# A six-layer stack on one core: the last tile of the down product with its low half in free rows, the first copy of rows made earlier, and new orders of work

### What is the reference?

```python
for i in range(6):
    x = attn_layer(shift_tokens(x), Wqkv[i], q_scale[i], k_scale[i], Wo[i]) + x   # 16 heads of 64, windows of 64
    x = ffn_layer(shift_tokens(x), ln_g[i], ln_b[i], W1[i], b1[i], W2[i], b2[i]) + x

def ffn_layer(x, g, bln, W1, b1, W2, b2):
    ...
    hg = xn @ W1 + b1
    a, gate = jnp.split(hg, 2, -1)                # 682 hidden columns each
    return a * gelu(gate) @ W2 + b2
```

### What was edited?

Three things are changed. The low half of the last hidden tile (62 rows) is written into rows 64 to 125 of the tile that holds the high half, and the weights of that tile are repeated in these rows, so its product is two matmuls for each half of the tokens in place of three. The first copy into `ycur` is made by the attention phase, which now owns it with the other constants. The cyclic lists of all four engines are new, and a unit of a pair of heads may lie more than one step back.

```diff
 # PE_SLOTS (from the end of the first long slot on; old)
-    [("weigh values", 0, 6), ("scores", 0, 3), ("turn probs", 0, 5), ("v", 0, 1), ("w2", 0, 3),
-     ("weigh values", 0, 5), ("scores", 0, 2), ("turn probs", 0, 4), ("wo", 2, 2), ("w2_last", 0, 3), ("v", 1, 1),
-     ("wo", 3, 2), ("tr", 5, 1), ("v", 2, 1), ("v", 3, 1), ("xt", 0, 0), ("turn probs", 0, 3),
-     ("weigh values", 0, 4), ("scores", 0, 1), ("tr", 6, 1), ("tr", 7, 1), ("qk", 0, 0), ("weigh values", 0, 3),
-     ("scores", 0, 0)],
-    [("xnt", 0, 2)],
-    [("qk", 1, 0), ("turn probs", 0, 4), ("wo", 0, 1), ("qk", 2, 0), ("weigh values", 0, 4), ("scores", 0, 1),
 # new
+    [("qk", 7, 1), ("weigh values", 0, 6), ("scores", 0, 3), ("v", 0, 1), ("turn probs", 0, 5), ("w2", 0, 3),
+     ("scores", 0, 2), ("weigh values", 0, 5), ("turn probs", 0, 4), ("wo", 2, 2), ("w2_last", 0, 3), ("wo", 3, 2),
+     ("v", 1, 1), ("tr", 5, 1), ("v", 2, 1), ("v", 3, 1), ("xt", 0, 0), ("tr", 6, 1), ("weigh values", 0, 4),
+     ("scores", 0, 1), ("turn probs", 0, 3), ("tr", 7, 1), ("qk", 0, 0), ("turn probs", 0, 2),
+     ("weigh values", 0, 3), ("xnt", 0, 2), ("qk", 1, 0)],
+    [("scores", 0, 1), ("weigh values", 0, 3), ("wo", 0, 1), ("qk", 2, 0), ("turn probs", 0, 2), ("tr", 0, 0),
...
 # the product of the last tile
+                    if last:
+                        a, cols = hh[0:MIXED, i % 2, j, t * P:(t + 1) * P], slice(OFFS[u] + j * DIM, OFFS[u] + (j + 1) * DIM)
+                        pe.matmul(bank_[:, t * DIM:(t + 1) * DIM], a, wh[0:MIXED, cols], start=False, stop=False,
+                                  skip_group_check=True)
+                        mm = pe.matmul(bank_[:, t * DIM:(t + 1) * DIM], a, wl[0:MIXED, cols], start=False, stop=True,
+                                       skip_group_check=True)
+                        continue
...
         def low_hidden(m, i):
             dve.wait_ge(hh_ready, 3 * m + i + 1)
-            ve.tensor_tensor(hl[0:FP, i % 2], hid[0:FP, 2 * i:2 * i + 2, :], hh[0:FP, i % 2].bitcast(F32),
+            if i < 2:
...
+            ve.tensor_tensor(hl[0:FP, 0, 0], hid[0:FP, FT - 2, :], hh[0:FP, 0, 0].bitcast(F32), ALU.subtract)
+            ve.tensor_tensor(hh[HALF:MIXED, 0, 1], hid[0:REST, FT - 1, :], hh[0:REST, 0, 1].bitcast(F32),
                              ALU.subtract).then_inc(hl_ready, 1)
...
 # xt on PE, the copy in the stack, and the copy in the attention phase
-                pe.wait_ge(ycur_in, 16 * (m + 1))
+                if later(m):
+                    pe.wait_ge(ycur_in, 16 * m)
...
-            if on(n):
+            if on(n) and later(n):
...
+                sp.wait_ge(y_normed, 1)
+                settle(sp)
+                sp.dma_start(ycur[:].rearrange("p t d -> p (t d)"), y_of(0)).then_inc(next_in, 16)
         if first:
-            sp.wait_ge(next_in, 16 * 3)
+            sp.wait_ge(next_in, 16 * 4)
...
 # packing of the down weights
+            if 2 * i + j == FT - 1:
+                out[:, HALF:MIXED, o:o + DIM] = w2[:, FT - 1, :REST]
```

More of the change, by code:

```diff
@@ L53 @@
 PE_SLOTS = [
-    [("qk", 4, 1)],
-    [("up", 0, 3), ("tr", 2, 1), ("weigh values", 0, 5), ("scores", 0, 2), ("tr", 3, 1), ("turn probs", 0, 4),
-     ("qk", 5, 1), ("up", 1, 3), ("tr", 4, 1), ("scores", 0, 1), ("weigh values", 0, 4)],
-    [],
-    [("turn probs", 0, 5), ("qk", 6, 1), ("up", 2, 3), ("qk", 7, 1)],
-    [("weigh values", 0, 6), ("scores", 0, 3), ("turn probs", 0, 5), ("v", 0, 1), ("w2", 0, 3),
-     ("weigh values", 0, 5), ("scores", 0, 2), ("turn probs", 0, 4), ("wo", 2, 2), ("w2_last", 0, 3), ("v", 1, 1),
-     ("wo", 3, 2), ("tr", 5, 1), ("v", 2, 1), ("v", 3, 1), ("xt", 0, 0), ("turn probs", 0, 3),
-     ("weigh values", 0, 4), ("scores", 0, 1), ("tr", 6, 1), ("tr", 7, 1), ("qk", 0, 0), ("weigh values", 0, 3),
-     ("scores", 0, 0)],
-    [("xnt", 0, 2)],
-    [("qk", 1, 0), ("turn probs", 0, 4), ("wo", 0, 1), ("qk", 2, 0), ("weigh values", 0, 4), ("scores", 0, 1),
-     ("tr", 0, 0), ("turn probs", 0, 3), ("qk", 3, 0), ("weigh values", 0, 3), ("gate", 0, 2), ("gate", 1, 2),
-     ("turn probs", 0, 2), ("gate", 2, 2), ("tr", 1, 0), ("scores", 0, 0)],
-    [("wo", 1, 1)],
+    [],
+    [("turn probs", 0, 5)],
+    [("gate", 2, 3)],
+    [("tr", 1, 1), ("scores", 0, 5), ("wo", 1, 2), ("qk", 4, 1), ("up", 0, 3), ("tr", 2, 1), ("weigh values", 0, 7),
+     ("scores", 0, 4), ("turn probs", 0, 6), ("tr", 3, 1), ("qk", 5, 1), ("up", 1, 3), ("tr", 4, 1),
+     ("scores", 0, 3), ("weigh values", 0, 6), ("qk", 6, 1), ("turn probs", 0, 5), ("up", 2, 3)],
+    [("qk", 7, 1), ("weigh values", 0, 6), ("scores", 0, 3), ("v", 0, 1), ("turn probs", 0, 5), ("w2", 0, 3),
[4 more added lines that the diff above has]
+    [("scores", 0, 1), ("weigh values", 0, 3), ("wo", 0, 1), ("qk", 2, 0), ("turn probs", 0, 2), ("tr", 0, 0),
+     ("scores", 0, 0)],
+    [("weigh values", 0, 3), ("qk", 3, 0), ("gate", 0, 2)],
+    [("gate", 1, 2)],
 ]
@@ L71 @@
     [],
[L72 to L84, removed]
-    [],
-    [("low outputs", 0, 5)],
+    [("invert", 0, 7), ("xt", 0, 1), ("low outputs", 0, 9), ("mask", 0, 6), ("norm rows", 0, 3), ("qk", 0, 1),
+     ("invert", 0, 6), ("low outputs", 0, 8), ("xnt", 0, 3), ("mask", 0, 5), ("qk", 1, 1), ("wo", 0, 2),
+     ("low outputs", 0, 7), ("invert", 0, 5), ("low rows", 0, 3), ("qk", 2, 1), ("mask", 0, 4), ("qk", 3, 1),
+     ("gate", 0, 3), ("low outputs", 0, 6), ("gate", 1, 3), ("gate", 2, 3), ("mask", 0, 3), ("invert", 0, 4),
+     ("norm keys", 0, 1), ("wo", 1, 2), ("qk", 4, 1), ("up", 0, 3), ("invert", 0, 3), ("mask", 0, 2),
+     ("scale queries", 0, 1), ("low outputs", 0, 5), ("low hidden", 0, 3), ("qk", 5, 1), ("invert", 0, 2),
+     ("up", 1, 3), ("mask", 0, 1), ("low outputs", 0, 4), ("qk", 6, 1), ("up", 2, 3), ("low outputs", 0, 3),
+     ("invert", 0, 1), ("low hidden", 1, 3), ("mask", 0, 0), ("qk", 7, 1), ("low outputs", 0, 2)],
@@ L87 @@
+    [],
+    [("low hidden", 2, 3), ("mask", 0, 1)],
+    [("wo", 2, 2), ("add ffn", 0, 3)],
+    [],
+    [("wo", 3, 2), ("norm keys", 1, 1), ("invert", 0, 5), ("row stats", 0, 2)],
+    [("scale queries", 1, 1)],
 ]
 ACT_SLOTS = [
-    [("move turned", 0, 6), ("exponentials", 0, 4), ("high outputs", 0, 6), ("xnt", 0, 3), ("qk", 2, 1),
-     ("tr", 0, 1), ("move turned", 0, 5), ("high outputs", 0, 5), ("qk", 3, 1), ("exponentials", 0, 3),
-     ("move turned", 0, 4), ("tr", 1, 1), ("gelu", 0, 3), ("qk", 4, 1), ("exponentials", 0, 2)],
@@ L92 @@
[L92 to L101, removed]
+    [("v", 3, 2), ("high outputs", 0, 8), ("tr", 6, 2), ("move turned", 0, 7), ("tr", 7, 2), ("qk", 0, 1),
+     ("exponentials", 0, 5), ("high outputs", 0, 7), ("move turned", 0, 6), ("qk", 1, 1), ("xnt", 0, 3),
+     ("high outputs", 0, 6), ("exponentials", 0, 4), ("qk", 2, 1), ("move turned", 0, 5), ("tr", 0, 1), ("qk", 3, 1),
+     ("exponentials", 0, 3), ("high outputs", 0, 5), ("move turned", 0, 4), ("tr", 1, 1), ("gelu", 0, 3),
+     ("qk", 4, 1), ("exponentials", 0, 2), ("tr", 2, 1), ("high outputs", 0, 4), ("tr", 3, 1), ("move turned", 0, 3),
+     ("up", 0, 3)],
@@ L102 @@
+    [("qk", 5, 1), ("exponentials", 0, 2), ("tr", 4, 1), ("qk", 6, 1), ("move turned", 0, 3), ("high outputs", 0, 4)],
+    [("up", 1, 3)],
+    [],
+    [("exponentials", 0, 4), ("high outputs", 0, 6), ("qk", 7, 1), ("up", 2, 3), ("move turned", 0, 5), ("v", 0, 1),
+     ("high outputs", 0, 5), ("exponentials", 0, 3), ("exponentials", 0, 2), ("v", 1, 1), ("tr", 5, 1)],
+    [],
+    [("move turned", 0, 6), ("v", 2, 1)],
+    [("xt", 0, 0)],
 ]
 POOL_SLOTS = [
-    [((17, 18), 3, 0), ("rotate", 5, 1)],
+    [((4, 5), 1, 0), ("rotate", 6, 1), ((11, 12), 2, 0), ((17, 18), 3, 0), ("normalise", 0, 0)],
@@ L105 @@
     [],
[L106 to L117, removed]
+    [("rotate", 7, 1), ((12, 13), 2, 0), ("inverse norms", 1, 1), ("rope tables", 0, 0), ("normalise", 0, 1),
+     ("inverse deviation", 0, 2), ("normalise", 0, 0), ((5, 6), 1, 0)],
@@ new lines @@
+    [((0, 1), 0, 0), ((18, 19), 3, 0), ((19, 20), 3, 0)],
+    [((13, 14), 2, 0), ("rotate", 0, 0), ((6, 7), 1, 0), ("normalise", 0, 1), ((14, 15), 2, 0), ("rotate", 1, 0)],
+    [((20, 21), 3, 0), ((1, 2), 0, 0), ((7, 8), 1, 0), ((15, 16), 2, 0), ("rotate", 2, 0), ("normalise", 0, 1),
+     ("rotate", 3, 0)],
+    [("inverse norms", 0, 0), ("normalise", 0, 1), ("rotate", 4, 0), ((8, 9), 1, 0), ((21, 22), 3, 0),
+     ((16, 17), 2, 0), ((9, 10), 1, 0), ((2, 3), 0, 0), ("normalise", 0, 0), ((3, 4), 0, 0), ((22, 23), 3, 0)],
@@ L118 @@
+    [((23, 24), 3, 0), ("rotate", 5, 0), ("normalise", 0, 0), ((24, 25), 3, 0), ((10, 11), 1, 0)],
 ]
@@ L133, in stack_phase @@
     raw = sb("raw", [P, 2, 512])
-    rope_base, mask, ident, prm = consts
+    rope_base, mask, ident, prm, ycur = consts
     qk_tok = next_phase.rows
@@ L139, in stack_phase @@
     b2 = sb("b2", [P, DIM])
-    ycur = sb("ycur", [P, TILES, DIM])
     xth = sb("xth", [P, KD, SEQ + 1], F32R)
@@ L369, in w2_part @@
                     last = i == 2 and j == 1
+                    if last:
```

(28 more changed lines are left out.)

### Where does the old version spend its time?

How to read it: one execution, slowest core, us unless ns; L and a number is a source line. 1 busy time by engine, 2 the same in 40 slices (tenths; PEclk the granted TensorE clock), 3 DMA queues, 4 the chain that set the end, 5 groups by cost and what they waited for, 6 DMA issues and landing times. The chain is left out here.

```text
span 3362.8 us, 94088 instructions
## 1 busy us (share of the span) xinstructions
PE 3192.5 (95%) x29920; PEld 2730.7 (81%) x29920; DVE 2807.9 (84%) x8982; ACT 2510.4 (75%) x6927; POOL 2272.1 (68%) x2042
## 2 busy tenths in 40 slices
PE   7996899999999999999999999999999999879989
PEld 5774788888888888888888888888888888767769
DVE  6995788898888888888888888888888888669954
ACT  6884777777877777787778777777877787658952
POOL 6775665598656897657975579855799565456630
PEclk8998999999999999999999999999999999979999
DMA  2110000011000110000100001000011000010000
GB/s 70 55 37 28 9 5 9 14 32 45 10 9 4 36 41 20 6 7 30 41 26 5 8 23 42 29 9 8 16 42 35 8 4 5 28 42 23 14 4 23
DMA packets 36875, 75.81 MB, mean 23 GB/s; under 512 B 6096, under 2 KB 14112, under 8 KB 36736
## 3 DMA queue, kind: packets, MB, share of 16 engines
q0 software_dynamic: 12448, 41.96, 4.5%
q1 hardware_dynamic: 24288, 32.22, 2.9%
HBM read 54.25 MB, written 4.19 MB: 17 GB/s over the span
## 5 line engine op out<-in xcount | busy, mean ns | idle before, releaser
L678 ACT ACTIVATE probs<-probs,nbias,qsc 128x128 f32<-128x128 f32 x1536 | 740.5, 485 | 139.6 <-DVE nbias L464 138.8
L844 POOL TENSOR_TENSOR qk_tok<-qk_tok,rot_tmp 128x512 f32<-128x512 f32 x384 | 496.2, 1292 | 381.6 <-DVE rot_tmp L511 381.4
L837 POOL TENSOR_TENSOR probs<-probs,rinv 128x512 f32<-128x512 f32 x384 | 425.3, 1108 | 212.2 <-DVE rinv L448 212.2
L260 PE MATMUL ps_mm<-wh,xth 128*128 128x512 f32 x1152 | 484.5, 421 | 8.6 <-ACT v L707 3.4
L262 PE MATMUL ps_mm<-wh,xtl 128*128 128x512 f32 x1152 | 455.7, 396 | 0.0
L261 PE MATMUL ps_mm<-wl,xth 128*128 128x512 f32 x1152 | 455.0, 395 | 0.0
L458 DVE CUSTOM_DVE_ANT_0 probs<-ps_sim,mask 128x128 f32<-128x128 f32 x1536 | 351.5, 283 | 43.3 <-issue 22.4
L698 ACT ACTIVATE squares<-ps_mm 128x512 f32<-128x512 f32 x384 | 229.9, 599 | 127.5 <-PE ps_mm L262 110.6
L260 PE MATMUL ps_mm<-xnh,wh 128*124 128x256 f32 (+1 forms) x1056 | 305.8, 290 | 7.0 <-DVE xnl L559 3.3
L505 DVE TENSOR_TENSOR qk_tok<-ps_mm,rope 128x512 f32<-128x512 f32 x384 | 262.4, 683 | 52.0 <-ACT squares L698 44.2
L511 DVE TENSOR_TENSOR rot_tmp<-ps_mm,rope 128x256 f32<-128x256 f32 x768 | 286.3, 414 | 21.4 <-POOL qk_tok L844 21.4
(11 more groups left out here) (254 smaller groups left out, 10205.0 us busy)
## 6 DMA issues: line engine op xcount, KB each, us to landing
raw<-in_stack_w POOLq DMA_DIRECT2D x98, 256.0 KB, 3.0
ycur<-y SPq DMA_DIRECT2D x48, 256.0 KB, 2.3
raw<-in_stack_w POOLq DMA_DIRECT2D x20, 248.0 KB, 3.0
a_raw<-in_stack_w POOLq DMA_DIRECT2D x16, 256.0 KB, 3.0
shifted<-y SPq DMA_DIRECT2D x48, 56.0 KB, 1.9
c_raw_int<-in_ffn_w POOLq DMA_DIRECT2D x9, 256.0 KB, 3.0
y<-in_x SPq DMA_DIRECT2D x8, 256.0 KB, 2.8
a_c_in_tile<-in_ctx SPq DMA_DIRECT2D x8, 256.0 KB, 3.1
```

Of the source, the lines that this page charges most:

```text
L260: pe.matmul(out, lhs_h, rhs_h, start=start, stop=False, **kw)
L678: mm = sc.activation(probs[:, r % 2, c, :], probs[:, r % 2, c, :], ACT.Exp, bias=nbias[:, r, c:c + 1], scale=qsc[:, p, c:c + 1], accum_out ...
L837: gp.tensor_tensor(probs[:, r % 2], probs[:, r % 2], rinv[:, r, :].unsqueeze(2).broadcast_to([P, BLOCKS, P]), ALU.mult).then_inc(normed, 1)
L844: gp.tensor_tensor(qk_tok[:, which, t, :], qk_tok[:, which, t, :], rot_tmp[:], ALU.add).then_inc(qk_rotated, 1)
```

### What were the times without the change?

| what | value |
|---|---|
| median of 3 runs | 3370.4 us (3366.61 to 3371.17) |
| the profiled execution | 3364.5 us, span 3362.8 us |
| TensorE (PE) busy over the span | 3192.5 us, 95% |
| VectorE (DVE), ScalarE (ACT), GpSimd (POOL) busy | 84%, 75%, 68% |
| PE busy in 600 to 2600 us, five stretches of 400 us | 394.3, 394.5, 394.4, 394.4, 394.6 us |
| DVE, ACT, POOL busy in 1400 to 1800 us | 350.7, 312.1, 300.2 of 400 us |
| PE busy in 280 to 360 us, where the stack begins | 48.4 of 80 us |
| PE busy in 2900 to 3000 us, where it ends | 68.7 of 100 us, granted clock 0.78 |
| granted TensorE clock in 360 to 2900 us | 1.00 |

### Faster or slower?

The edit hardly moved the run time (-0.26%).

Over 22 runs of each kernel the changed one takes 3358.62 us (3348.73 to 3367.19) and the one before 3367.61 us (3360.19 to 3374.36). The ratio is 0.9974, with a 95% interval of 0.9967 to 0.9982: faster by 9.0 us, interval 6.1 to 11.1 us. The forecast was 3349 us, a gain of 21.4 us. The measured time lies in the range, but the gain is less than half of the forecast one.

What follows compares the result with a forecast made beforehand. The prediction took TensorE, 98.6% busy from 600 to 2600 us, to bound the kernel where the change acts. It summed 3370.4 - 11.3 - 3.5 - 7 = 3348.6 us and predicted 3349 us, range 3332 to 3361 us.

Steps and rivals of the forecast that it cites:

- 96 matmuls less: Last hidden tile's product, 48 steps: two 256-column matmuls fewer each, 0.117 us apiece, 11.3 us in all.
- new orders of work: Cyclic lists of the engines: TensorE's wait before the normalised rows mostly goes, up to 20 us; 7 us counted.
- an earlier copy: Start of the stack: the first turn no longer waits for its copy of rows, about 3.5 us gained.
- TensorE has no slack: TensorE, 600 to 2600 us, 98.6% busy: cannot hide the removed matmuls, so all 11.3 us should be seen.
- room for one more short instruction: VectorE, about 88% busy: the split subtraction adds one short instruction a step, which it has room for.
- the mean of 0.42 us: TensorE's mean wait before xnt, 15.6 us over 37 samples; v 1, some 1.4 us, placed ahead should mostly remove it.
- sharing it in a new order may bring waits: Three banks shared in a new order and moved pair units may bring waits; only 7 us counted for reordering.
- The rival, that the new lists double the waits (3389 us): VectorE or ScalarE late once more each step: 0.70 us a sample doubles, adding 34 us; slower by over 0.2%: 0.06.

### Why was the prediction right in sign and wrong in size?

**The main cause.** The forecast added 11.3 us for 96 matmuls less (two a step, 0.117 us each), 7 us for new orders of work and 3.5 us for an earlier copy. The copy alone gave 3.6 us. If it gave as much in the whole, the other two gave 5.4 us together in place of 18.3 us, and each of them alone gave nothing: 3369.9 us with the smaller tile alone and 3369.7 us with the new lists alone, against 3367.5 us. Two steps of the forecast failed. One is that TensorE has no slack, so that two matmuls less are seen in full: they are seen only if VectorE frees a shared PSUM bank in time. The other is the price of 7 us for the new orders, which by themselves had too little to remove. The forecast also took the two for independent, and they are not.

VectorE ended its read of that bank only 0.30 us before TensorE took the bank again. With the tile alone TensorE finishes the down product 0.234 us sooner, but VectorE's read of it does not come sooner, because it stands behind another read in VectorE's list: it begins 0.77 us behind the last down matmul in place of 0.54 us. The next product in that bank began 0.14 us behind the end of the read and lost 0.18 us in most steps and 0.22 to 0.24 us in the others. With the same tile and that one read moved ahead of the other in VectorE's list, the kernel took 3359.5 us against 3365.9 us. The same move without the tile gave nothing (3366.0 against 3365.9 us). So the tile's gain depends on the order of work.

The new lists also let it through. With the tile and the early copy on the old lists the kernel took 3364.5 us, with the new lists on top 3358.6 us. In the changed kernel the read of the bank begins 0.51 us behind the last down matmul and ends 0.34 us before the next use, which is not held:

```profile
1416.27 0.28 PE L371 MATMUL ps_mm<-wl,hh 126*128 126x256 f32 x1
...
1416.78 0.68 DVE L621 TENSOR_TENSOR y<-ps_mm,y 128x512 f32 x1
...
1417.80 0.40 PE L256 MATMUL ps_mm<-wh,xth 128*128 128x512 f32 x1
```

The profiles show the same in the steps. A step goes from the turn of one sample's rows to that of the next. The table has the 42 steps from the fourth turn in the stack to the forty-sixth:

| kernel | 42 steps, us |
|---|---|
| before; with only VectorE's read moved ahead; with the early copy alone | 2278.9; 2276.4; 2276.9 |
| new lists alone | 2275.3 |
| tile alone; tile and copy, old lists | 2276.3; 2276.4 |
| tile and VectorE's read moved ahead, old lists otherwise | 2269.4 |
| the whole change | 2267.9 |

The first row is the spread among kernels whose steps are the same; 1.8 us of the kernel before's own figure is one step of 57.3 us that takes 55.4 to 55.6 us each time it comes again.

**Two matmuls a step taken out, 11.3 us, all of it to be seen: right as a price, wrong as a gain.** The distance of 0.117 us between matmuls holds. On the old lists nothing of it was seen. With the new lists the tile gives 0.18 us of 0.234 in a step in which GpSimd reloads no weights (53.46 to 53.28 us) and 7.4 us over the 42 steps. The rest, 0.054 us, goes to the low half, which VectorE now makes in two instructions. Its one subtraction of 124 x 512 took 0.68 us; now there are two:

```profile
1414.13 0.42 DVE L562 TENSOR_TENSOR hl<-hid,hh 124x256 fp32r<-124x256 f32 x1
...
1414.56 0.42 DVE L563 TENSOR_TENSOR hh<-hid,hh 62x256 fp32r<-62x256 f32 x1
...
1415.15 0.34 PE L256 MATMUL ps_mm<-wh,hh 124*128 124x256 f32 x1
...
1415.32 0.28 PE L257 MATMUL ps_mm<-wl,hh 124*128 124x256 f32 x1
```

These are rows of the changed kernel. The second subtraction ends at 1414.98 us, only 0.17 us ahead of the product that needs it, and that product's first matmul is drawn out from 0.28 to 0.34 us and followed after 0.17 us, not 0.12. The forecast said that VectorE, busy 88% of the time, has room for one more short instruction. It has, but what counts is the distance to the product that uses the result. The Trainium skill ("Perfetto Trace Analysis", section Optimizing Scalar/DVE Operations) gives an overhead of about 60 ns of engine time for each VectorE instruction on SBUF, which shows about twice in a profiled duration. The rows agree in kind: 0.84 us in two for 0.68 us in one.

**The first copy of rows made earlier, 3.5 us: right.** Alone it gave 3.6 us (interval 1.3 to 7.4 us).

**The new orders, 7 us: wrong.** Alone they gave nothing (3369.7 against 3367.5 us, interval of the ratio 0.9996 to 1.0014). The forecast divided 26 us of waits by 37 samples and held the mean of 0.42 us against a unit of 1.4 us placed ahead of the turn of the normalised rows. But the view of the waits has 15 waits of up to 1.8 us on those rows and 10 of up to 2.2 us on the probabilities. All fall in the steps in which GpSimd reloads weights, four of eight, and the other steps had none to remove. The new lists shortened the wait on the rows to 10.5 us and that on the probabilities to 5.4 us, raised another from 1.7 to 4.7 us, and made a step in which no weights are reloaded 0.03 us longer. Over the 42 steps that is 1.1 to 1.6 us less than the two other kernels with the old steps, and 1.1 us of it is lost again in the first three steps (145.2 against 144.1 us). On top of the tile and the copy the lists were worth 6.0 us, near to the 7 us counted. That is luck: the reason is the bank, of which the forecast said only that sharing it in a new order may bring waits.

**The rival, that the new lists double the waits (3389 us): did not occur.** TensorE's waits from 600 to 2600 us fell from 27.7 to 23.0 us. Nor is a cost of the early copy in the attention phase ahead of the stack shown: that phase ended late in all three profiles with the copy, but in one of five without it too, and with the copy alone the time fell by 3.6 us.

**What stays open.** By the steps the full change should give more than 9.0 us. The 42 steps are 8.5 to 11.0 us shorter than in the kernels with the old steps, and the early copy adds 3.6 us, while the interval ends at 11.1 us. Part of the rest is in the filling of the pipeline: the first three steps take 146.2 us against 144.1 us, 1.3 us of which come with the early copy (and are in its 3.6 us) and 1.1 us with the new lists. In the profile of the changed kernel the time from the last turn to the next phase's first product is also longer, 129.8 against 126.2 us, with the granted clock at 0.84 from 2910 to 2925 us. The same time is 126.5 us with the new lists alone and 126.8 us with the tile and the copy, so neither brings this about by itself. One profile of each kernel does not tell whether it belongs to the change or to that execution, and no run was made for it.

### What carries over to other kernels?

An engine that is 99% busy is not the only bound: before an instruction is taken from it, look at each resource that it gives back and takes again (a PSUM bank, a semaphore of another engine) and read from the timeline how far ahead of its next use it is free. From that margin take the time between the end of the read and the start of what it lets go; here it was 0.14 us, so that 0.30 us of margin did not cover 0.234 us saved. If what is left is smaller than what you save, move the other engine's read forward in the same edit. Two changes that meet at such a resource have no prices of their own: here each gave nothing alone and both together 5.4 us. A wait in the trace must be read with its count, since a mean over all steps promises a gain in steps that have no wait.

### What did the runs show of the hardware that was not expected?

A held matmul need not appear as idle time. With the tile alone TensorE has no gap in the profile at the held product. The 0.18 us show as the first matmul drawn 0.38 in place of 0.28 us, as longer distances between starts, and as a wait of the weight load ahead of it (0.34 us, with no releaser named). The waits of the engine PE do not have it; those of the weight loads do. From 600 to 2600 us the group that holds this load waited 88 times, 30.1 us, with the tile alone, and 52 times, 17.0 us, when VectorE's read was moved ahead: 36 waits fewer in 37 samples.

The weight load of the next product in the bank came 0.12 or 0.13 us behind the end of VectorE's read in all six kernels with TensorE's old list. It delayed the product only in the two that had the smaller tile and VectorE's old list: only there it came too late to be hidden under the matmul ahead.

A subtraction of 62 partitions x 256 takes VectorE 0.42 us, as long as one of 124 partitions x 256: half the partitions save nothing.

The Trainium skill ("Perfetto Trace Analysis", section Optimizing Tensor Performance) wants independent products to rotate through PSUM banks so that the evacuation of one overlaps the matmuls of the next. This kernel does so with three banks, and its trace agrees with the rule and shows its margin: one unit of 1.40 us stands between the down product and the next use of its bank, and a read of 0.68 us that starts 0.77 us behind the down product's last matmul is enough to hold TensorE, while one that starts 0.50 us behind it is not.

VectorE's first sum behind the attention phase's last product began between 295 and 304 us in profiles of kernels whose TensorE work in that phase is the same. In the changed kernel, whose phase ended late, the granted clock from 280 to 302 us was 0.77, against 0.96 before, so part of it was granted at 1.2 GHz in place of 2.4 GHz. It was 0.78 and 0.67 in two kernels whose sum began at 303.5 and 304.2 us. But it was 1.00 in one where the sum began at 298.9 us, so the clock is not all of the difference.
